# The kept copy of the first normalisation moves from VectorE to GpSimd in the projection stage

## The edit

GpSimd gets a function `normalize1` that makes `x1` of batch `then` after it has made the powers of `after`; VectorE no longer makes it. A new semaphore `x1_ready` counts the finished batches. Since `normalize1` reads `mv2` and `rs2`, VectorE's statistics of batch n wait until `x1` of batch n - 2, which has the same buffers, is made. VectorE also waits for all of `x1` ahead of the wkv stage.

```diff
+        ..., x1_ready = ..., sem("x1_ready")
...
+            def normalize1(s):
+
+                pool.wait_ge(powers_ready, s.n + 1)
+                for q in range(s.nt):
+                    ins = nc.gpsimd.tensor_scalar(tile(x1, s.tile + q), tile(hid, s.tile + q), mv2[:, s.par, q, 0:1],
+                                                  rs2[:, s.par, 0, q:q + 1], ALU.subtract, ALU.mult)
+                ins.then_inc(x1_ready, 1)
+
             powers(Step(0, 0, 0))
 
             def projection_round(now, then, after):
                 if after:
                     powers(after)
+                if then:
+                    normalize1(then)
                 if now and now.n in (4, 7):
                     i = now.n == 7
                     scaled, w = (rf_scaled, rf_w) if i else (kf_scaled, kf_w)
...
                     hold(dve, text_even_loaded, s.pair * 16 + 16)
+                at_least(dve, x1_ready, s.n - 1)
                 statistics(s, s.par, stat_step, stats_ready, hid)
...
                 if then:
                     low_half(then, halves1, hi_ready, lo_ready)
-                    for q in range(then.nt):
-                        V.tensor_scalar(tile(x1, then.tile + q), tile(hid, then.tile + q), mv2[:, then.par, q, 0:1],
-                                        rs2[:, then.par, 0, q:q + 1], ALU.subtract, ALU.mult)
...
             dve.wait_ge(mlp_split, 4)
+            dve.wait_ge(x1_ready, 1 + B)
             dve.wait_ge(k_stored, 2 + 2 * B)
```

More of the change, by code:

```diff
@@ L210, in fusion_kernel @@
             sem(n) for n in ("stat_step", "stats_ready", "power_step", "powers_ready", "z_ready", "z_turned"))
-        hi_ready, lo_ready, z16_ready = sem("hi_ready"), sem("lo_ready"), sem("z16_ready")
+        hi_ready, lo_ready, z16_ready, x1_ready = sem("hi_ready"), sem("lo_ready"), sem("z16_ready"), sem("x1_ready")
         lnw_ready, mlp_scaled, mlp_hi_ready, mlp_split = (sem(n) for n in ("lnw_ready", "mlp_scaled", "mlp_hi_ready", "mlp_split"))
```

## What the kernel has to compute

```python
h = jnp.concatenate([tok(x, W), txt], axis=1)          # (8, 528, 192)
x1 = layernorm(h)                                      # the kept copy
# attention block, run on x1
z  = ln(x1, ln1_w, ln1_b)
k, v, sr = z @ Wk.T, z @ Wv.T, sigmoid(z @ Wr.T)
x2 = x1 + (sr * bi_wkv(decay / T, first / T, k, v)) @ Wo.T
x2 = x2 + sigmoid(ln(x2) @ Wr_f.T) * (square(relu(ln(x2) @ Wk_f.T)) @ Wv_f.T)
h = h + x2
# quantised feed-forward block
h = h + ffn(layernorm(h))
```

## The kernel as it stood

| quantity | value |
|---|---|
| median of 3 runs | 512.37 us (510.77 to 513.52) |
| profiled execution, its own time | 513.53 us |
| its span | 511.4 us |
| TensorE busy in the span | 422.1 us (83%) |
| VectorE busy | 388.8 us (76%) |
| ScalarE busy | 250.2 us (49%) |
| GpSimd busy | 281.2 us (55%) |
| mean granted TensorE clock | 0.915 |
| the chain that ended last, by engine | PE 65%, DVE 18%, issue 8%, ACT 5%, POOL 2%, DMA 1% |

### Profiler output for the unedited kernel

The page is one execution under the profiler, slowest core; times in us unless marked ns, Lnnn a source line. Parts: engine busy times, 40 slices in busy tenths (PEclk is TensorE's granted clock), DMA queues, the critical chain, the costliest instruction groups (busy, mean ns, idle before and its releaser), DMA issues.

```text
span 511.4 us, 6817 instructions
## 1 busy us (share of the span) xinstructions
PE 422.1 (83%) x2395; PEld 315.8 (62%) x2395; DVE 388.8 (76%) x805; ACT 250.2 (49%) x373; POOL 281.2 (55%) x282
## 2 busy tenths in 40 slices
PE   5899896688878887877568976999999999999933
PEld 5654344466656665656445844868787878785912
DVE  5779977999999999897264466567887879695652
ACT  1257674533433343341124335657576767676532
POOL 2133522899999998986222153435566464746051
PEclk9999997988988897989757978999999999999976
DMA  8700000000000000000040000000000010001000
GB/s 329 215 0 1 1 2 0 1 0 1 1 0 1 1 0 0 0 1 0 1 163 1 0 1 0 33 7 2 32 2 33 0 32 1 32 1 33 0 32 31
DMA packets 10609, 12.66 MB, mean 25 GB/s; under 512 B 720, under 2 KB 9296, under 8 KB 10576
## 3 DMA queue, kind: packets, MB, share of 16 engines
q1 hardware_dynamic: 9712, 9.77, 5.8%
q10 hardware_dynamic: 864, 2.47, 1.2%
HBM read 8.99 MB, written 3.24 MB: 24 GB/s over the span
## 4 chain that ended last, share of the span: by engine, by line
PE 65%; DVE 18%; issue 8%; ACT 5%; POOL 2%; DMA 1%; ACTq 0%; POOLq 0%; DVEq 0%
PE psum L1138 14%; PE psum L1283 13%; PE psum L1209 9%; PE psum L1200 5%; PE psum L1201 4%; PE psum L1287 3%; PE psum L1322 2%; PE psum L1311 2%; PE psum L1132 2%; PE psum L1312 2%; PE psum L1237 2%; PE psum L1238 2%; DVE psum L696 1%; DVE arena L670 1%; DVE arena L690 1%
## 5 line engine op out<-in xcount | busy, mean ns | idle before, releaser
L1283 PE MATMUL psum<-vf_w,arena 128*128 128x192 f32 x396 | 72.3, 333 | 2.7 <-ACT arena L1045 2.0
L1283 PEld LDWEIGHTS psum<-vf_w,arena 128*128 128x128 f32 x396 | 65.8, 194 | 4.8 <-ACT arena L1045 2.4
L1209 PE MATMUL psum<-arena,id 128*128 128x272 f32 (+1 forms) x240 | 60.9, 403 | 7.7 <-DVE arena L711 7.7
L1200 PE MATMUL psum<-k_all,id 128*128 128x272 f32 (+1 forms) x96 | 39.0, 497 | 29.7 <-DVE arena L717 25.9
L1209 PEld LDWEIGHTS psum<-arena,id 128*128 128x128 f32 x240 | 47.6, 199 | 17.3 <-DVE arena L711 8.5
L1040 ACT ACTIVATE arena<-psum,bias 128x512 f32<-128x512 f32 (+1 forms) x54 | 34.9, 652 | 31.9 <-PE psum L1138 31.9
L1056 ACT ACTIVATE arena<-psum,col,scale 128x512 f32<-128x512 f32 (+1 forms) x54 | 36.0, 745 | 21.9 <-PE psum L1312 21.5
L1200 PEld LDWEIGHTS psum<-k_all,id 128*128 128x128 f32 x96 | 22.5, 245 | 38.2 <-issue 33.8
L471 POOL TENSOR_SCALAR rs<-mv 128x4 f32<-128x4 f32 (+1 forms) x9 | 2.4, 266 | 76.6 <-DVE mv L794 76.6
L421 POOL TENSOR_TENSOR arena<-arena 128x1056 f32<-128x1056 f32 x12 | 23.4, 1948 | 25.3 <-DVE psum L676 25.3
L1138 PE MATMUL psum<-z,kf_w 128*128 128x512 f16 x150 | 35.6, 399 | 1.6 <-ACT z L938 1.6
(11 more groups left out here) (177 smaller groups left out, 1134.3 us busy)
## 6 DMA issues: line engine op xcount, KB each, us to landing
hid<-txt SPq DMA_DIRECT2D x8, 384.0 KB, 3.7
out<-hid SPq DMA_DIRECT2D x8, 384.0 KB, 2.6
arena<-kf_src ACTq DMA_DIRECT2D x1, 768.0 KB, 7.0
arena<-w SPq DMA_DIRECT2D x1, 768.0 KB, 6.0
arena<-rows SPq DMA_DIRECT2D x1, 672.0 KB, 4.4
arena<-attn_w ACTq DMA_DIRECT2D x1, 576.0 KB, 4.7
vf_w<-vf_src ACTq DMA_DIRECT2D x1, 576.0 KB, 9.4
arena<-tok_w SPq DMA_DIRECT2D x1, 576.0 KB, 11.2
```

The source lines that it names most:

```text
L1200: pe.matmul(gain[par][:, cols], id32[:], slot(k_all, j)[:, at:at + n], start=True, stop=False)
L1209: mm = pe.matmul(gain[par][:, cols], id32[:], part, start=i == 0, stop=i == 2)
L1283: pe.matmul(ps[:, 0:C], kf[:, g, cols], vf_w[:, g], start=g == 0, stop=g == G - 1)
```

## Forecast, written ahead of the run

The loop of `z`, statistics and powers, growing from 5.4 to 6.8 us, was to pass TensorE's roughly 6.4 a batch. Terms 5 x 0.4 + 2 - 1.2 gave about 3 us more: 515.2 us, between 511.0 and 518.5.

## On the chip

The edit cost 2.5% of the run time.

The changed kernel takes 524.9 us (median of 4 runs, 524.23 to 527.48), the kernel before 512.88 us beside it: a ratio of 1.0248, 95% interval 1.0209 to 1.0288, some 12.0 us slower. The profiled execution took 527.48 us, its span is 525.7 us. It is the slowest execution of the changed kernel, so the two profiled spans lie 14.3 us apart (525.7 and 511.4 us).

The account below looks back on a forecast made before the run.

Parts of the forecast that it names:

- a slower kernel as the likeliest side: For the whole kernel: slower by over 0.5% had chance 0.50, within 0.5% 0.42, faster by over 0.5% 0.08.
- At most TensorE's gaps, 2.4 us, can be won.: Projection stage: TensorE nearly full, idle only in gaps such as 0.72 and 1.65 us; closing both caps the gain.
- The loop of `z`, statistics and powers holds no copy.: Projection stage: normalisation `z` 1.25, statistics 1.5, powers 2.7 with hand-offs, about 5.4 us; removing VectorE's copy doesn't shorten it.
- A 128x192 operation takes GpSimd 0.62 us, four take 2.6.: GpSimd's price for the moved copies: 0.62 us per 128x192 operation, some 2.6 us for four.
- the forecast turn of 6.8: Loop of `z`, statistics and powers: 5.4 us plus an estimated 1.4 a turn, above TensorE's roughly 6.4 a batch.
- The copies hold `z`, which goes from 1.25 to 2.6 us.: VectorE's four normalisations `z` meet GpSimd's copies, are held for each GpSimd instruction; estimated 1.4 us more a turn.
- The weight split, now behind four copies, delays the powers of batch 7 by some 2 us.: GpSimd's queue: the split, L409, stands behind four copies and delays batch 7's powers by some 2 us.
- Five turns at 0.4 us over TensorE's pace.: Projection stage: loop of 6.8 us against TensorE's roughly 6.4 a batch, over five turns, 5 x 0.4 us.

## Afterwards

### Why the prediction was wrong

The forecast was 515.2 us with a range to 518.5 and a slower kernel as the likeliest side. The side was right, but in part by luck: the growth of the turns, 5 x 0.4 us, rested on the copies holding `z` on VectorE, and that was not the cause. The 524.9 us lie far outside the range.

**The main cause.** The copy on GpSimd takes 4.0 to 4.4 us a batch, against 1.25 us on VectorE, and it stands inside the loop that paces the stage. The new wait makes the statistics of batch n + 1 wait for the copy of batch n - 1, that copy runs on GpSimd right behind the powers of batch n, and the powers of batch n + 1 need these statistics. A turn is powers 2.3, copies 4.4, statistics 1.5 and hand-offs: 8.43 to 8.45 us in the trace, where a batch took 6.1 on average before (18.3 us for three). Two runs show that it is the length of the copies and the places where they stand. With two of four copies given back to VectorE and the wait kept, the kernel took 513.72 us (ratio 1.0023). With all copies on GpSimd but four sets of means and powers instead of two, so that the statistics no longer waited for the copy, it took 519.06 us (ratio 1.0137), 6.4 us over the kernel before where the change lost 12.0: some half of the loss is the wait's. The rest comes of the copies that stand in GpSimd's queue ahead of the next powers: there GpSimd worked all but without a pause from 36 us on and `z` waited 9.2 us for powers, by that run's trace; no run takes this half away alone.

Step by step:

- *At most TensorE's gaps, 2.4 us, can be won.* Right. With no copy on any engine the kernel took 510.83 us, ratio 0.9969, some 1.6 us less than before.
- *The loop of `z`, statistics and powers holds no copy.* This step failed. It was read from the kernel before, where it is true (the shortest turn between two full batches took 5.46 us there), and kept for the kernel after, although the diff's wait puts the copy on it. The prediction followed `z` as the only link between one powers and the next. In the trace after, the statistics waited 13.9 us for the copy and `z` only 2.5 us for the powers.
- *A 128x192 operation takes GpSimd 0.62 us, four take 2.6.* This step failed too, in size: the price came from a sum of two tensors. A subtract-and-multiply by two per-partition scalars took 1.00 us with VectorE idle and up to 1.28 beside it, 4.0 to 4.4 for four. A product of a tile with itself, in the same place, took 0.48. The price of one form was used for another. By these figures the whole loss needed both misses, the place and the price: with 2.6 us for four copies the loop through them would be some 6.6 us (2.3 + 2.6 + 1.5 and 0.2 of hand-offs, an estimate from the trace after), about the forecast turn of 6.8, and with the products in place of the copies, 1.9 us a batch and the wait kept, the kernel took 515.51 us.
- *The copies hold `z`, which goes from 1.25 to 2.6 us.* Wrong for this form. Beside the real copies four `z` took 1.26 to 1.57 us; where the two began together, four `z` took 1.45 us in all, the first of them 0.57, while GpSimd made its first copy (1.09 us) and part of the second. With a two-tensor product in the copy's place they took up to 2.0, and 4.42 where the weight split (GpSimd's two 128x768 tensor-by-tensor subtractions) followed the products. The split was the row that the step was read from. The Trainium skill's SBUF — State Buffer, section "Who interferes with whom", says that when VectorE works in a two-port mode, whichever of the two engines comes first has the shared ports for its whole instruction, and the other is blocked. If `z` works in such a mode, which no run here shows by itself, that rule would have held it for each of the copies; the weight split and the products agree with it, the copies by scalars do not, and the measurement decides.
- *The weight split, now behind four copies, delays the powers of batch 7 by some 2 us.* Right: that turn took 10.50 us, 2.05 more than the 8.45 before it. In the kernel before the same turn took 9.84 us, since the split held VectorE's own copies there (3.90 us in place of 1.25), so against it the turn grew by 0.66 only.
- *Five turns at 0.4 us over TensorE's pace.* With 8.4 us a turn against TensorE's 6.4 it was 2.0. The sum had the right number of turns and the wrong length: with 2.0 it gives 10.8 us, and the loop lost 10.6.

From the powers of batch 3 (34.24 us before, 34.49 after) to those of the image batch (66.85 and 77.66) the loop loses 10.6 us. The stage's last stretch adds some. TensorE had stood idle for 3.79, 2.45 and 3.31 us ahead of three of its groups of transposes, and each of the three stretches that follow shows a lower granted clock, where the kernel before has 1.00. Below are the three stretches of the kernel after, then the stretch of the kernel before at the same batch as the last of them (busy time of PE, PEld, DVE, ACT, POOL, then the clock):

```profile
45.60:54.00 8.40, 8.37 (x45) 4.08 (x46) 4.58 (x16) 4.44 (x6) 6.49 (x7) 0.80 0.01 2
...
62.50:71.00 8.50, 8.49 (x44) 3.85 (x45) 6.10 (x16) 3.96 (x6) 8.29 (x8) 0.80 0.00 1
...
80.40:88.00 7.60, 7.58 (x37) 3.77 (x38) 2.02 (x4) 3.54 (x6) 5.00 (x6) 0.80 0.01 2
```

```profile
69.50:76.00 6.50, 6.50 (x41) 3.22 (x41) 3.36 (x9) 3.79 (x7) 1.10 (x2) 1.00 0.01 3
```

At 0.80 of full speed on average (a mix of the two levels, 1.2 and 2.4 GHz) the transposes and fifteen matmuls of the last stretch took 1.46 and 4.42 us in place of 0.83 and 3.52, so about 1.5 us more, behind the loop. In the first two the fifteen matmuls took 4.88 and 5.06 us, but the statistics next in time still waited 2.3 us for the copy, so the loop did not get longer by it. The spans of the later stages differ by another 1.6 us in these two profiles, where no code was changed; and the first projection matmul came at 22.94 us after and 24.45 before. Neither was isolated, and the causes stay open.

### What to carry to other kernels

When work moves to another engine, draw the loop again with the waits that the move needs: here a buffer's reuse, guarded by a wait, put the moved work between two links that it had not touched. Price the operation by a row of the same form on the same engine, scalars and tensors told apart, and ask what stands behind it in that engine's queue. And first ask what the engine that gives the work away would gain: VectorE was busy for 38.3 of the 39.5 us from 30 to 69.5 us in the kernel before, and yet 9.6 us less work was worth about 1.6 us.

### What the runs showed of the hardware

- On GpSimd a 128x192 f32 subtract-and-multiply by two per-partition scalars took 1.00 us undisturbed, and a product of a tile with itself 0.48 us: the form with one tensor read took twice as long. The Trainium skill's GPSIMD Engine Reference, section "4.1 Engine selection", calls one-input work roughly line-rate and two-input work the slow one. By these runs it is the other way round for this pair of operations, and the measurement decides.
- GpSimd's operations on two tensors held VectorE's tensor-by-scalars operation instruction for instruction (0.55 to 0.56 us each beside products of 0.5 us, up to 1.7 beside the weight split). GpSimd's operation by two scalars, 1.00 to 1.28 us long, hardly did: beside it four of VectorE's took 1.26 to 1.57 us in all, against 1.25 undisturbed.
